# Destination indices of all edge tiles turned once and read back as broadcast rows, in a graph layer kernel

### What does this kernel compute?

```python
# x (10000, 512), src and dst (5000,), dst sorted, edge_attr (5000, 64)
edge_feat = concatenate([x[src], x[dst], edge_attr], axis=-1)
h = mish(edge_feat @ W1 + b1)
messages = mish(h @ W2 + b2)
agg = segment_sum(messages, dst, num_segments=x.shape[0])
u = mish(concatenate([x, agg], axis=-1) @ W3 + b3)
out = u @ W4 + b4
y = x + out
g = (y - mean(y)) * rsqrt(var(y) + 1e-5) * gamma + beta
result = layernorm(x + g)
```

### Which lines change?

All 40 columns of destination numbers are transposed by one TensorE instruction in the first group, copied from PSUM to SBUF by ScalarE and stored as 40 rows of 125 in DRAM. The SyncE queue reads four rows for each group, broadcast to 125 partitions, into one SBUF buffer: for group 0 ahead of the third piece of the table, for group g behind the wait that `same` of group g - 1 is made. The nine later reads stand in the queue before the loads of W3, W4 and the node rows. VectorE compares with the SBUF buffer, TensorE no longer waits for `same` before it reuses the PSUM bank, and the four transposes of each group are gone.

```diff
--- before.py
+++ after.py
@@ -57,6 +57,7 @@
     assert LE * ET == E and NG * GT == ET and 2 * D == P and KC == GT == RING == 4 and NG >= 4
 
     pre = nc.dram_tensor("pre_table", (PT * P, H), F32).ap()
+    dst_rows = nc.dram_tensor("dst_rows", (ET, LE), F32).ap()
 
 
     start = -(-nc.sbuf_base // 64) * 64
@@ -131,6 +132,8 @@
     agg = place("agg", [P, GT, H], F32)
     at_ea_all = at[0]
     ea_all = place("ea_all", [P, ET, D], F32)
+    dst_turned = place("dst_turned", [P, LE], F32)
+    dst_row = place("dst_row", [P, GT * LE], F32)
     at_end = at[0]
 
 
@@ -219,6 +222,9 @@
 
     dst_sum_ready = nc.alloc_semaphore("dst_sum_ready")
     turned_dst = nc.alloc_semaphore("turned_dst")
+    dst_copied = nc.alloc_semaphore("dst_copied")
+    dst_stored = nc.alloc_semaphore("dst_stored")
+    dst_row_in = nc.alloc_semaphore("dst_row_in")
     same_part_ready = nc.alloc_semaphore("same_part_ready")
     same_ready = nc.alloc_semaphore("same_ready")
     counted = nc.alloc_semaphore("counted")
@@ -336,7 +342,18 @@
             sp.dma_start(w3b_in, W3[H:2 * H, :].rearrange("(c p) n -> p c n", p=P)).then_inc(loaded_w3b, 16)
             sp.dma_start(b3_row, row(b3)).then_inc(loaded_b3, 16)
             sp.wait_ge(loaded_b3, 16)
+            def load_dst(g):
+                if g > 0:
+                    sp.wait_ge(same_ready, g)
+                lanes = dst_rows[g * GT:(g + 1) * GT, :].rearrange("(a j) p -> a (j p)", a=1)
+                sp.dma_start(dst_row[0:LE, :], lanes.to_broadcast([LE, GT * LE])).then_inc(dst_row_in, 16)
+
             for i in range(PIECES):
+                if i == 2:
+                    sp.wait_ge(dst_copied, 1)
+                    sp.dma_start(dst_rows, dst_turned[0:ET, :]).then_inc(dst_stored, 16)
+                    sp.wait_ge(dst_stored, 16)
+                    load_dst(0)
                 t, n = i * PIECE, min(PIECE, PT - i * PIECE)
                 if i >= 2:
                     sp.wait_ge(table_set[i % 2], 16 * (i // 2))
@@ -347,6 +364,8 @@
                 sp.dma_start(tile_, row(v)).then_inc(loaded_rows, 16)
 
 
+            for g in range(1, NG):
+                load_dst(g)
             sp.wait_ge(turned_x, XC * NG)
             sp.dma_start(w34_in[:, 0:KC, :], W3[0:H, :].rearrange("(c p) n -> p c n", p=P)).then_inc(loaded_w3a, 16)
             sp.dma_start(w34_in[:, KC:2 * KC, :], W4.rearrange("(c p) n -> p c n", p=P)).then_inc(loaded_w4, 16)
@@ -598,8 +617,6 @@
                     if past(g):
                         pe.wait_ge(eat_ready, g)
                 elif c == 1:
-                    if past(g - 1):
-                        pe.wait_ge(same_ready, g - 1)
                     if past(XC * g):
                         pe.wait_ge(ft_split, XC * g)
                 else:
@@ -621,17 +638,10 @@
                                      ident[0:LE, 0:LE])
                 t.then_inc(turned_ea, 1)
 
-            def turn_dst(g):
-
-                pe.wait_ge(dst_sum_ready, g + 1)
-                if isinstance(g, int) and g == NG - 1:
-                    pe.wait_ge(xt_split, RING)
-                else:
-                    pe.wait_ge(ft_split, XC * (g + 2))
-                for j in range(GT):
-                    t = pe.transpose(ps[0:LE, TURN + 1, j * LE:(j + 1) * LE],
-                                     dst_sum[0:LE, j:j + 1].to_broadcast([LE, LE]), ident[0:LE, 0:LE])
-                t.then_inc(turned_dst, 1)
+            def turn_dst():
+
+                pe.wait_ge(dst_float, 2)
+                pe.transpose(ps[0:ET, ROWS + 1, 0:LE], dst_f[0:LE, :], ident[0:LE, 0:LE]).then_inc(turned_dst, 1)
 
             def w1_part(mb, c):
 
@@ -670,6 +680,8 @@
             def z_tile(g, j):
                 if isinstance(g, int) and g == 0 and j == 0:
                     pe.wait_ge(w_split, XC + 1 + 2 * KC)
+                if isinstance(g, int) and g == 0 and j == 1:
+                    pe.wait_ge(dst_copied, 1)
                 pe.wait_ge(mish_split, NB * (g + 1))
                 if z_bank(g, j) != ROWS + j % 2:
                     pe.wait_ge(vn_ready, NB * NG - KC + j + 1)
@@ -717,6 +729,7 @@
                     w1e_part(mb)
                 turn_chunk(1, 0)
                 turn_chunk(1, 1)
+                turn_dst()
                 keep_warm(ROWS, WARM)
                 for mb in range(KC):
                     if mb < KC - 1:
@@ -728,7 +741,6 @@
 
             def group(g):
 
-                turn_dst(g - 1)
                 w1_product(g)
                 z_tile(g - 1, 0)
                 turn_chunk(g + 1, 0)
@@ -777,7 +788,6 @@
             def last_rows():
 
                 g = NG - 1
-                turn_dst(g)
                 w3_block(0, 0, 0)
                 w3_block(0, 0, 1)
                 z_tile(g, 0)
@@ -801,8 +811,6 @@
                 pe.wait_ge(x_in[k % RING], 16 * (b * (UNROLL // RING) + k // RING + 1))
                 if past(a + k - 1):
                     pe.wait_ge(xt_split, a + k - 1)
-                if isinstance(a, int) and a + k in (1, 5):
-                    pe.wait_ge(same_ready, NG - 1 if a + k == 1 else NG)
                 for c in range(KC):
                     t = pe.transpose(ps[:, TURN + k % 2, c * P:(c + 1) * P],
                                      x_row[:, k % RING, c * P:(c + 1) * P], ident)
@@ -956,6 +964,8 @@
                 mish_blocks(0, 0, before_last=lambda: ft_hi(1, 0))
                 for c in range(1, 4):
                     ft_hi(1, c)
+                act.wait_ge(turned_dst, 1)
+                act.activation(dst_turned[0:ET, :], ps[0:ET, ROWS + 1, 0:LE], ACT.Copy).then_inc(dst_copied, 1)
                 act.wait_ge(loaded_w3b, 16)
                 for c in range(KC):
                     weight_hi(w3b[0][:, c, :], w3b_in[:, c, :])
@@ -1231,11 +1241,12 @@
 
             def same_dst(g):
 
-                dve.wait_ge(turned_dst, g + 1)
+                dve.wait_ge(dst_row_in, 16 * (g + 1))
+                dve.wait_ge(dst_sum_ready, g + 1)
                 if past(GT * g):
                     dve.wait_ge(sum_done, GT * g)
                 for j in range(GT):
-                    dve.tensor_scalar(same[0:LE, j, :], ps[0:LE, TURN + 1, j * LE:(j + 1) * LE],
+                    dve.tensor_scalar(same[0:LE, j, :], dst_row[0:LE, j * LE:(j + 1) * LE],
                                       dst_sum[0:LE, j:j + 1], None, ALU.is_equal).then_inc(same_part_ready, 1)
                 dve.wait_ge(same_part_ready, GT * (g + 1))
                 dve.tensor_tensor(same_below[0:LE], same[0:LE].bitcast(F32),
```

### What does the profiler show before the change?

How to read it: one execution, slowest core, us unless ns; L and a number is a source line. 1 busy time by engine, 2 the same in 40 slices (tenths; PEclk the granted TensorE clock), 3 DMA queues, 4 the chain that set the end, 5 groups by cost and what they waited for, 6 DMA issues and landing times.

```text
span 1120.7 us, 17338 instructions
## 1 busy us (share of the span) xinstructions
PE 1060.3 (95%) x5092; PEld 875.0 (78%) x5092; DVE 827.8 (74%) x1470; ACT 702.0 (63%) x1222; POOL 556.6 (50%) x788
## 2 busy tenths in 40 slices
PE   7979999999999999999985999999999999999983
PEld 6858878888888888888764888888888888888872
DVE  3775667675858676767624798888888988888874
ACT  3644554555555555555426688787888878788773
POOL 4320314232332415020230678787787878787797
PEclk8989999999999999999995999999999999999996
DMA  7799514132222314060346455455455555554311
GB/s 219 216 378 374 138 22 101 35 78 55 57 56 56 75 37 96 16 150 19 52 89 199 123 169 170 150 174 163 150 176 161 167 155 165 163 174 144 123 67 48
DMA packets 73761, 144.48 MB, mean 129 GB/s; under 512 B 8944, under 2 KB 9069, under 8 KB 73597
## 3 DMA queue, kind: packets, MB, share of 16 engines
q1 hardware_dynamic: 61562, 112.55, 32.1%
q0 software_dynamic: 12160, 31.46, 13.7%
HBM read 92.05 MB, written 51.94 MB: 128 GB/s over the span
## 4 chain that ended last, share of the span: by engine, by line
PE 77%; DMA 5%; DVE 5%; issue 4%; POOL 3%; ACT 2%; POOLq 0%; DVEq 0%; SPq 0%; ACTq 0%
PE ps L271 22%; PE ps L273 22%; PE ps L272 22%; DMA pre_table<-agg,add_row 5%; PE ps L807 3%; PE ps L836 3%; PE ps L611 2%; POOL rstd L553 1%; DVE n_buf L1175 1%; PE ps L689 1%; PE ps L690 1%; DVE n_buf L1166 1%; PE ps L646 1%; PE ps L645 1%; DVE w_row L1422 1%
## 5 line engine op out<-in xcount | busy, mean ns | idle before, releaser
L458 POOL DMA_INDIRECT pre_table<-agg,add_row x40 | 67.3, 1683 | 317.6 <-PE ps L611 140.8
L271 PE MATMUL ps<-w_hi,ut_hi 128*128 128x512 f32 x316 | 133.2, 422 | 5.2 <-DVE ut_lo L1385 5.2
L271 PE MATMUL ps<-ft_hi,w_hi 128*128 128x500 f32 x320 | 127.2, 397 | 7.6 <-issue 6.9
L273 PE MATMUL ps<-w_hi,ut_lo 128*128 128x512 f32 x316 | 126.7, 401 | 0.0
L271 PE MATMUL ps<-xt_hi,w3a_hi 128*128 128x512 f32 (+1 forms) x320 | 126.2, 394 | 0.0
L273 PE MATMUL ps<-ft_hi,w_lo 128*128 128x500 f32 x320 | 126.2, 394 | 0.0
L272 PE MATMUL ps<-w_lo,ut_hi 128*128 128x512 f32 x316 | 126.2, 399 | 0.0
L273 PE MATMUL ps<-xt_hi,w3a_lo 128*128 128x512 f32 (+1 forms) x320 | 125.3, 392 | 0.0
L272 PE MATMUL ps<-ft_lo,w_hi 128*128 128x500 f32 x320 | 125.3, 391 | 0.0
L272 PE MATMUL ps<-xt_lo,w3a_hi 128*128 128x512 f32 (+1 forms) x320 | 124.4, 389 | 0.0
L516 POOL TENSOR_TENSOR x_again<-x_again,beta_row 128x512 f32<-128x512 f32 x79 | 120.7, 1528 | 0.0
(11 more groups left out here) (113 smaller groups left out, 2815.8 us busy)
## 6 DMA issues: line engine op xcount, KB each, us to landing
pre_table<-b_row SPq DMA_DIRECT2D x20, 1024.0 KB, 5.6
x_row<-in_x SPq DMA_DIRECT2D x79, 256.0 KB, 4.0
x_again<-in_x SPq DMA_DIRECT2D x79, 256.0 KB, 2.8
pre_row<-pre_table SPq DMA_DIRECT2D x79, 256.0 KB, 4.1
out_rows<-o_row SPq DMA_DIRECT2D x78, 256.0 KB, 2.9
w_in<-in_L_gnn_W SPq DMA_DIRECT2D x5, 1024.0 KB, 7.7
ea_all<-in_edge_attr SPq DMA_DIRECT2D x1, 1125.0 KB
w3b_in<-in_L_gnn_W SPq DMA_DIRECT2D x1, 1024.0 KB, 26.8
```

Of the source, the lines that this page charges most:

```text
L271: pe.matmul(out_, lhs[0], rhs[0], start=first, stop=False)
L273: return pe.matmul(out_, lhs[1], rhs[0], start=False, stop=last)
L458: pool.indirect_dma_start(out=pre, out_offset=bass.IndirectOffsetOnAxis(ap=add_row[:, j:j + 1], axis=0), in_=agg[:, j, :], in_offset=None, ...
```

### How fast was the old version?

| what | value |
|---|---|
| time, median of 3 runs | 1118.93 us (1118.7 to 1119.28) |
| the profiled execution | 1122.5 us, span 1120.7 us |
| granted TensorE clock, mean | 0.972 |
| TensorE matmul busy | 1060.3 us, 95% of the span |
| VectorE, ScalarE, GpSimd busy | 74%, 63%, 50% |
| one group of edges (288.0 to 340.4) | 52.40 us, TensorE busy 52.36, granted clock 1.00, DMA share 0.30 |

### What was predicted before the run?

TensorE was taken to bound the stage of edges, with slack on the other engines and the DMA. 1118.9 - 3.6 (transposes) + 0.25 (ScalarE copy) = 1115.6; predicted 1115.5 us, range 1112.8 to 1118.0.

### Did it help?

Run time stayed within half a per cent, up by 0.21%.

| | before | changed |
|---|---|---|
| time, median of 22 runs | 1118.99 us | 1121.49 us |
| range of the runs | 1117.37 to 1121.09 | 1117.00 to 1123.99 |
| ratio, 95% interval | | 1.0021 [1.0013, 1.0028] |
| the profiled execution, span | 1120.7 us | 1121.0 us |
| TensorE matmuls, busy | 5092, 1060.3 us | 5053, 1059.2 us |

The kernel became 0.21% slower, 2.5 us; 1115.5 was forecast. The two profiled executions are both longer than their kernel's median (1122.5 us before, above all 22 runs in the table, and 1122.73 changed), and their spans differ by 0.3 us only: the traces show where time is lost and gained, the medians how much in all.

What follows compares the result with a forecast made beforehand.

Steps and rivals of the forecast that it cites:

- Four transposes and a slower first product at the head of a group: Head of an edge group on TensorE: removing them saves 0.45 us, eight times on the path, 3.6 us.
- The first four taken as free: First four transposes, before TensorE's 6.92 us wait for VectorE's copy of the edge attributes: removing them gains nothing.
- The loads of W3, W4 and the node rows: Queued behind last broadcast read; if they took 28 us, TensorE and ScalarE stall about 8 us: 1123 us; slower 0.10.
- in the stage of edges TensorE is busy without a gap and the other engines and the DMA have slack: Edge stage: TensorE is the limit, gapless through each group of 52.4 us; other engines and DMA have slack.
- the store and the first read have slack: Before the first addition: they cost nothing; the table's writes start some 3 us later but end before 123.1.
- The copy on ScalarE: One added copy in the first group, on the path, holding back the edge attributes' copy: estimated at 0.25 us.

### Why was the prediction wrong?

The forecast was 1115.5 us against 1118.9, faster by 0.3%; measured were 1121.49 against 1118.99, slower by 0.21%.

The main cause: one wait in edge group 2, which the forecast had not looked at. VectorE keeps the table rows for GpSimd's additions in one buffer, and before it writes those of group 1 it waits for the four additions of group 0, which run from about 123 to 147 us. In the changed kernel the first of them took 7.92 us instead of 5.84, VectorE went on 2.31 us later, TensorE stood 4.31 us instead of 1.62, and its clock then fell. With a second buffer, so that VectorE doesn't wait, and everything else of the change left as it is (but for group 2 taken out of the loops of two engines), the changed kernel took 1112.78 us where the kernel before took 1120.90 on that chip, a ratio of 0.9932 [0.9913, 0.9951] to the kernel before; the kernel before with the same buffer took 1116.10, a ratio of 0.9969 [0.9956, 0.9981]. So with the wait in both kernels the change loses 2.5 us, and with the wait in neither it gains 3.3 us, as forecast: the loss goes through this wait.

The second buffer is worth 1 - 0.9932/1.0021 = 0.9% or some 10 us in the changed kernel (two ratios from two chips) and 0.3% or 3.5 us in the one before. Not all of that is the wait: the traces place 6.62 and 2.45 us of it in the stretch where the wait stands. In the profiled executions with the second buffer the time behind the last edge group is shorter as well (627.3 and 627.7 us from VectorE's last copy of the edge attributes to the end, where the eight others have 628.1 to 631.5), and why that is so is not shown; the two have it alike, so it hardly touches the 3.3 us between them.

Point by point:

- Four transposes and a slower first product at the head of a group, priced at 0.45 us, eight times, 3.6 us: right. A group went from 52.29 to 51.87 us, 0.42 less, 3.4 us for eight; with the wait cut in both kernels the change gains 3.3 us on one chip.
- The first four taken as free, since they stand before a wait of 6.92 us: right, the wait stayed, at 7.36 us.
- The loads of W3, W4 and the node rows, queued behind the last broadcast read, as the strongest way to a slower kernel, with 1123 us: the wrong one, they landed within 10.0 us of an issue at 508, and were wanted at 527.6.
- The steps that failed: that in the stage of edges TensorE is busy without a gap and the other engines and the DMA have slack, and, on that, that the store and the first read have slack since the table's writes, some 3 us later, still end before the first addition at 123.1, so that all this stands in the sum at nothing. The gapless group had been read at 288 to 340 us. Group 2 of the same kernel has a stretch of 54.76 us where a later one has 52.29: VectorE waited 6.16 us there for the additions and TensorE 1.62 us for VectorE. A wait of 1.62 us looked small among 1119 and was passed over; it says that there is no slack at all behind it. The writes did end in time, though later than forecast (the last was issued at 112.2 instead of 107.7 and landed at about 122.6 instead of 113.5), and the first addition started on time, at 123.48. But that was the wrong test: it then took 2 us longer beside what was still in flight, and those 2 us came out at the end, with the clock on top.
- The copy on ScalarE, 0.25 us in the sum: it took 0.26 us. Whether it delays anything the profiles don't tell from the spread of the first stage, whose end, by the copy of the edge attributes, lies anywhere from 118.0 to 122.3 us.

What in the change lengthens the first addition, the profiled executions show in part. The hold of the table is the part of the change by which SyncE waits for the copy and the store before it issues the table's third piece. The list gives the data that SyncE's queue moved while that addition ran; one broadcast read is 0.25 MB.

| profiled execution | SyncE's queue, MB | first addition, us | TensorE's wait, us |
|---|---|---|---|
| kernel before | 0 | 5.84 | 1.62 |
| changed kernel | 0.27 | 7.92 | 4.31 |
| changed kernel, on another chip | 0.01 | 5.78 | 1.29 |
| changed kernel, store and first read on ScalarE's queue (the table not held) | 0.04 | 6.56 | 2.29 |
| changed kernel, read for group 1 moved forward | 0.05 | 6.85 | 2.73 |
| changed kernel with both of these | 0 | 5.50 | 1.37 |
| kernel before with the hold of the table alone | 0.03 | 5.86 | 1.47 |
| kernel before with the later reads alone | 0.25 | 8.07 | 5.94 |
| changed kernel with the second buffer | 0.25 | 8.09 | none |
| kernel before with the second buffer | 0 | 5.70 | none |

Packets, MB and share of SyncE's queue during the first addition, in the changed kernel, in the same kernel on another chip, and in the kernel before with the later reads alone:

```profile
q1 hardware_dynamic: 143, 0.27, 11.1%
...
q1 hardware_dynamic: 7, 0.01, 0.6%
...
q1 hardware_dynamic: 130, 0.25, 10.0%
```

In the three executions with the long addition the read for group 1 fell on it; in the seven others it did not, or there was none. The hold is one thing that puts it there, since the queue reaches that read later: at 114.8 to 117.2 us in the three profiles with the hold and the read in its place, at 112.4 in the one without the hold. A read beside an addition is not enough in every case: in the changed kernel with the second buffer 0.25 MB also moved beside the third addition, which took 5.58 us.

The medians say less. With the table not held the kernel took 1118.32 us, a ratio of 0.9979 [0.9965, 0.9993] to the kernel before; with the read for group 1 moved forward as well, 0.9985 [0.9971, 0.9999]; with that read moved and the hold kept, 1.0005 [0.9993, 1.0017]. Only the kernels without the hold are faster than the one before, which speaks for the hold; but the kernel before with the hold alone was slower by no more than 0.11% [0.01, 0.22], and with the later reads alone by 0.14% [-0.01, 0.29], together less than what the change lost and gave up (2.5 + 3.3 us, 0.5%). How the loss divides between the hold and the read is not settled.

What stays open: executions of one program differ here. The changed kernel on the other chip had no long addition and no fall of the clock in its profile, and its median there was 0.10% [-0.06, 0.26] above the kernel before. How often the read falls on the addition is not known, since one execution of each kernel was profiled on a chip; and why moving the read away, with the hold kept, left the median where it was (1.0005 against 1.0010 on one chip) is not known either.

The Trainium skill, "DMA: Bandwidth & Descriptors", section "Issuing engines are not separate DMA queues", says that transfers started by the scalar, sync or gpsimd engine end up on the same 16 DMA engines and interleave. This case agrees: an addition from GpSimd's queue took 7.92 to 8.09 us with 0.25 to 0.27 MB of SyncE's queue beside it, and 5.50 to 6.85 us with at most 0.05 MB.

### What carries over to other kernels?

A short wait of the limiting engine is a place where slack has run out, also when the share of busy time and the groups around it show none: follow it back (here TensorE to VectorE to the additions) and ask of every transfer that a change adds whether it falls on the end of that chain. That a new transfer is done before another begins is not the question; what is in flight beside the critical one, and what its queue pushes back, is. A small buffer that is reused once a group can cost more than the change that is tried on it: a second copy of 16 bytes a partition gained 0.3% by itself and 0.9% on the changed kernel.

### What did the runs show of the hardware?

- A TensorE wait of 4.31 us was followed by a stretch at the lower clock level of 1.2 GHz (granted clock 0.72 over 158 to 170 us, one product 0.79 us long), and one of 5.94 us likewise; waits of 1.29 to 2.73 us in the same place left it at 2.4 GHz (granted clock 1.00). What the fall costs, the stretch between VectorE's copies of the edge attributes in groups 1 and 2 shows, against the same stretch without the wait (51.88 us with the change, 52.31 without). Less TensorE's wait, it was longer by 0.82 to 0.87 us in the six executions in which the clock stayed up (54.76 us in the kernel before, with a wait of 1.62), by 2.31 in the changed kernel (58.50) and by 2.52 in the one with the wait of 5.94 (60.77). So the lower clock cost about 1.5 to 1.7 us, an estimate from these differences, and in the changed kernel it is 1.5 of the 4.2 us that were lost there. The Trainium skill, "TensorE: Matmul & The Clock Gate", section "What's actually happening", says that an idle array falls back to the half clock; the trace agrees.
- The broadcast read of 125 partitions, with nothing beside it, kept three tenths of the DMA engines' time busy at 116 GB/s. By the Trainium skill, "DMA: Bandwidth & Descriptors", section "Why a DMA increments its semaphore by 16 and not by 1", a direct copy is spread over the largest number up to 16 that divides its outer sizes. For 125 partitions that makes 5 of 16, an estimate from the page, and the share of 0.31 agrees. The window of the changed kernel from 250 us:

```profile
250.00:251.50 1.50, 1.50 (x8) 1.28 (x7) 1.28 (x5) 0.00 (x0) 0.00 (x0) 1.00 0.31 116
```

- VectorE's four compares took 0.85 us from SBUF where they had taken 1.10 from PSUM, which nothing waited for.
